# One denominator row moved from ScalarE to VectorE, and the last stage's two projections in separate loops

### What does this kernel compute?

```python
c_kv = h @ W_dkv + b_dkv; c_q = h @ W_dq + b_dq          # 1024 -> 128
k = c_kv @ W_uk + b_uk;   v = c_kv @ W_uv + b_uv         # per head 48, 64
q_base = c_q @ W_uq + b_uq; q_rot = c_q @ W_qr + b_qr; k_rot = h @ W_kr + b_kr
# rotary on 8 of the 16 rot columns; q = [q_base, q_rot], k = [k, k_rot]
attn = softmax(q k^T / 8); out = (attn @ v).reshape(..., 1024) @ W_o + b_o
x = layernorm(x + out)
w = round(W_ffn / s) * s,  s = max|W_ffn| / 7            # int4 simulated
x = layernorm(x + x @ w + bias + (x @ a) @ b)            # a, b: rank 16
```

### Which lines change?

Two edits. First, the second denominator row of a head pair is copied by VectorE, as the first of its three copies at a boundary; ScalarE keeps the other row. Second, the last stage's tail takes the form that the tails of the other stages have: all four blocks of the first projection, then all four of the second, with one buffer `tA`, the PSUM bank 7, and the second weights loaded into `wbuf` once the first weights have been used. Before, the last stage put each block's second projection right behind its first, with a second buffer `tA2` and second statistics cells in Vsb and the second weights loaded early into Ksb.

```diff
         def ep_start(PIDX2):
             lastG = PIDX2 * NKC + NKC - 1
             op_ = 512 * (PIDX2 % 2)
+            c2 = cp(bcast_sb[32:33, 0:512], PS[64:65, 2560:3072],
+                    waits=[("sPE", denb[lastG])] +
+                          ([("sDV", bcf_[PIDX2 - 1])] if PIDX2 > 0 else []))
             cp(oun_sb[0:64, op_:op_ + 512], PS[0:64, 2048:2560],
-               waits=[("sPE", denb[lastG])] +
-                     ([("qOD", norm_[PIDX2 - 2])] if PIDX2 > 1 else []))
+               waits=[("qOD", norm_[PIDX2 - 2])] if PIDX2 > 1 else [])
             e = cp(oun_sb[64:128, op_:op_ + 512], PS[0:64, 2560:3072])
             oune[PIDX2] = e["sDV"]
             c1 = act(bcast_sb[0:1, 0:512], PS[64:65, 2048:2560], AF.Copy,
                      waits=[("sPE", denb[lastG])] +
                            ([("sDV", bcf_[PIDX2 - 1])] if PIDX2 > 0 else []))
-            c2 = act(bcast_sb[32:33, 0:512], PS[64:65, 2560:3072], AF.Copy)
-            dnev[PIDX2] = c2["sAC"]
-            return e["sDV"], c2["sAC"]
+            dnev[PIDX2] = c1["sAC"]
+            return e["sDV"], c2["sDV"]
...
             wdma0 = dma("gpsimd", rden[PIDX2:PIDX2 + 1, 0:512], bcast_sb[0:1, 0:512],
-                        sem="qBC", waits=[("sAC", c2_dv)] +
+                        sem="qBC", waits=[("sAC", dnev[PIDX2])] +
                         ([("qOD", norm_[PIDX2 - 1])] if PIDX2 > 0 else []))
             wdma = dma("gpsimd", rden[PIDX2:PIDX2 + 1, 512:1024],
-                       bcast_sb[32:33, 0:512], sem="qBC")
+                       bcast_sb[32:33, 0:512], sem="qBC",
+                       waits=[("sDV", c2_dv)])
...
         def tail_gen(qt=qt, tau=tau):
...
-            if last_qt:
...
-                    d = dma("gpsimd", Ksb[:, 2048 * cp_:2048 * (cp_ + 1)],
-                            wf_p[:, 2048 * cp_:2048 * (cp_ + 1)], sem="qWF",
...
             for sub in range(4):
...
-                            if sub == 3 and half == 1 and not last_qt:
+                            if sub == 3 and half == 1:
                                 st["wbuf_free"][cp_] = m["sPE"]
                                 t2lds[cp_] = dma(
                                     "gpsimd", wbuf[:, 2048 * cp_:2048 * (cp_ + 1)],
...
-                if last_qt:
-                    for _ in t2_sub_gen(sub, ctxL):
-                        yield
-            if not last_qt:
-                bb = dma("gpsimd", bbuf[:, :], dr["b_ffn"].partition_broadcast(128),
-                         sem="qBB", waits=[("sDV", st["bbuf_free"])])
...
-                xlds[0] = issue_xld(0)
-                xlds[1] = issue_xld(1)
-                for sub in range(4):
-                    for _ in t2_sub_gen(sub, ctxS):
-                        yield
+            bb = dma("gpsimd", bbuf[:, :], dr["b_ffn"].partition_broadcast(128),
+                     sem="qBB", waits=[("sDV", st["bbuf_free"])])
+            st["bf_ld"] = bb["qBB"]
...
+            xlds = {0: issue_xld(0), 1: issue_xld(1)}
+            for sub in range(4):
...
+                if sub + 2 <= 3:
+                    xlds[sub + 2] = issue_xld(sub + 2)
+                od = dma("scalar", out_d[tau + 128 * sub:tau + 128 * (sub + 1), :],
+                         tA[:, :], sem="qO", waits=[("sDV", st["ln_out"])])
```

More of the change, by code:

```diff
@@ L218, in build_program @@
               "qCw", "qX", "qO", "qH0", "qH1", "qTH0", "qTH1", "qB0", "qB1", "qB2", "qB3", "qBB", "qBC", "qOD", "qOL",
-              "qRp0", "qRp1", "qRp2", "qRp3", "qRp4", "qRp5", "qRp6", "qRp7", "qWF",
+              "qRp0", "qRp1", "qRp2", "qRp3", "qRp4", "qRp5", "qRp6", "qRp7",
               "qCVa", "qCVb", "qCVc", "qCVd", "qCVe",
@@ L812, in build_program, with ln_chain_gen @@
         tau = 512 * qt
-        def ln_chain_gen(prev_dv, par, buf=None, cells=None):
-            bA = tA if buf is None else buf
-            c1_, c2_, cm_, cv_, cr_ = cells if cells else (st1, st2, stm, stv, str_)
+        def ln_chain_gen(prev_dv, par):
             sqd = h2[:, 1024 * par:1024 * (par + 1)]
-            s1 = red(c1_[:, :], bA[:, :], ALU.add, waits=[("sDV", prev_dv)])
-            sq = tt(sqd, bA[:, :], bA[:, :], ALU.mult,
+            s1 = red(st1[:, :], tA[:, :], ALU.add, waits=[("sDV", prev_dv)])
+            sq = tt(sqd, tA[:, :], tA[:, :], ALU.mult,
                     waits=[("sDV", prev_dv)])
             yield
-            s2 = red(c2_[:, :], sqd, ALU.add, waits=[("sDV", sq["sDV"])])
+            s2 = red(st2[:, :], sqd, ALU.add, waits=[("sDV", sq["sDV"])])
             tail_state["sq_free"] = s2["sDV"]
-            m1 = ts(cm_[:, :], c1_[:, :], float(np.float32(1.0 / 1024.0)), ALU.mult,
+            m1 = ts(stm[:, :], st1[:, :], float(np.float32(1.0 / 1024.0)), ALU.mult,
                     waits=[("sDV", s1["sDV"])])
             yield
-            v0 = ts(cv_[:, :], c2_[:, :], float(np.float32(1.0 / 1024.0)), ALU.mult,
+            v0 = ts(stv[:, :], st2[:, :], float(np.float32(1.0 / 1024.0)), ALU.mult,
                     waits=[("sDV", s2["sDV"])])
-            ms = tt(c1_[:, :], cm_[:, :], cm_[:, :], ALU.mult,
+            ms = tt(st1[:, :], stm[:, :], stm[:, :], ALU.mult,
                     waits=[("sDV", m1["sDV"])])
             yield
-            vv = tt(cv_[:, :], cv_[:, :], c1_[:, :], ALU.subtract,
+            vv = tt(stv[:, :], stv[:, :], st1[:, :], ALU.subtract,
                     waits=[("sDV", ms["sDV"]), ("sDV", v0["sDV"])])
@@ L835, in ln_chain_gen @@
             yield
-            l1 = act(c2_[:, :], cv_[:, :], AF.Ln, bias=eps_sb[:, 0:1],
+            l1 = act(st2[:, :], stv[:, :], AF.Ln, bias=eps_sb[:, 0:1],
                      waits=[("sDV", vv["sDV"])])
-            l2 = act(cr_[:, :], c2_[:, :], AF.Exp, scale=-0.5,
+            l2 = act(str_[:, :], st2[:, :], AF.Exp, scale=-0.5,
                      waits=[("sAC", l1["sAC"])])
             yield
-            n1 = ts(bA[:, :], bA[:, :], cm_[:, 0:1], ALU.subtract,
+            n1 = ts(tA[:, :], tA[:, :], stm[:, 0:1], ALU.subtract,
                     waits=[("sDV", vv["sDV"]), ("sAC", l2["sAC"])])
             yield
-            n2 = ts(bA[:, :], bA[:, :], cr_[:, 0:1], ALU.mult,
+            n2 = ts(tA[:, :], tA[:, :], str_[:, 0:1], ALU.mult,
                     waits=[("sDV", n1["sDV"])])
@@ L851, in tail_gen @@
             x1w_s = [0, 0, 0, 0]
-            last_qt = qt == NQT - 1
             bb = dma("gpsimd", bbuf[:, :], dr["b_o"].partition_broadcast(128),
@@ L868, in tail_gen @@
             t2lds = {}
-            if last_qt:
[L870 to L882, removed]
-                    d = dma("gpsimd", Ksb[:, 2048 * cp_:2048 * (cp_ + 1)],
-                            wf_p[:, 2048 * cp_:2048 * (cp_ + 1)], sem="qWF",
[L885 to L888, removed]
-                    yield
[L890 to L942, removed]
-                    yield
[L944 to L964, removed]
-                               x1T2[:, 1024 * par + 128 * c:1024 * par + 128 * (c + 1)],
-                               rhs, waits=w2, start=(c == 0), stop=False)
-                        if c % 2 == 1:
-                            if sub == 3 and half == 1 and qt + 1 < NQT:
-                                st["wbuf_free"][cp_] = m["sPE"]
-                                if st["wpre"] is None:
-                                    st["wpre"] = {}
-                                st["wpre"][cp_] = dma(
-                                    "gpsimd", wbuf[:, 2048 * cp_:2048 * (cp_ + 1)],
-                                    wo_p[:, 2048 * cp_:2048 * (cp_ + 1)],
-                                    sem=qB[cp_],
-                                    waits=[("sPE", m["sPE"])])[qB[cp_]]
-                            yield
-                    m = mm(BKx, zb_sb[0:32, 0:128],
-                           bpad_sb[0:32, 512 * half:512 * (half + 1)],
-                           start=False, stop=True)
-                    st["lora_done"] = m["sPE"]
-                    e1w = [("sPE", m["sPE"]), ("qBB", ctx["bfld"]),
-                           (qTH[par], st["h2_qh"][par])]
-                    if st[ctx["tAq"]] and half == 0:
-                        e1w.append(st[ctx["tAq"]])
-                    e1 = tt(tAx[:, 512 * half:512 * (half + 1)], BKx,
-                            h2[:, 1024 * par + 512 * half:1024 * par + 512 * (half + 1)],
-                            ALU.add, waits=e1w + ([("sDV", e1d)] if e1d else []))
-                    e1d = e1["sDV"]
-                    st[ctx["bkfree"]] = e1["sDV"]
-                    yield
-                st["x1T_free"][par] = m["sPE"]
-                e2 = tt(tAx[:, :], tAx[:, :], ctx["bbuf"][:, :], ALU.add,
-                        waits=[("sDV", e1d), ("qBB", ctx["bfld"])])
-                if ctx["bbuf"] is bbuf:
-                    st["bbuf_free"] = e2["sDV"]
-                yield
-                for _ in ln_chain_gen(e2["sDV"], par, tAx, ctx["cells"]):
-                    yield
-                st["h2_free"][par] = st["sq_free"]
```

(123 more changed lines are left out.)

### What did one profiled run look like?

The page is one execution under the profiler, slowest core; times in us unless marked ns, Lnnn a source line. Parts: engine busy times, 40 slices in busy tenths (PEclk is TensorE's granted clock), DMA queues, the critical chain, the costliest instruction groups (busy, mean ns, idle before and its releaser), DMA issues.

```text
span 3208.6 us, 40181 instructions; the slowest of 8 cores (3175.4 to 3208.6 us)
## 1 busy us (share of the span) xinstructions
PE 2521.4 (79%) x10584; PEld 790.9 (25%) x10584; DVE 1150.9 (36%) x1482; ACT 2194.5 (68%) x2481; POOL 231.4 (7%) x393
## 2 busy tenths in 40 slices
PE   2456669999788978888889888988898888988433
PEld 1222312222222222222222222222222222222111
DVE  1356212123343334324332443244424342444243
ACT  1233359988678967787789777976798679887400
POOL 4000000000000000000000000000000000000000
PEclk6666679999899989998999999998999899999766
DMA  7322230001212121211120212021201220122101
GB/s 112 110 92 84 76 76 24 18 23 48 69 44 67 35 83 37 71 34 66 60 70 31 68 59 72 24 73 51 79 26 50 72 75 30 47 71 87 57 33 46
DMA packets 89939, 188.44 MB, mean 59 GB/s; under 512 B 20579, under 2 KB 50532, under 8 KB 89476
## 3 DMA queue, kind: packets, MB, share of 16 engines
q1 hardware_dynamic: 44292, 82.81, 8.9%
q0 software_dynamic: 31616, 77.88, 8.5%
q10 hardware_dynamic: 13824, 25.17, 2.1%
HBM read 144.65 MB, written 51.64 MB: 61 GB/s over the span
## 4 chain that ended last, share of the span: by engine, by line
PE 55%; DVE 13%; ACT 10%; DMA 10%; issue 9%; POOL 1%; DVEq 0%; SPq 0%; ACTq 0%; POOLq 0%
PE PS L237 52%; ACT Psb L249 5%; DVE bcast_sb L280 3%; DVE tA L254 3%; PE PS L243 2%; ACT bcast_sb L249 2%; ACT wkr_sb L249 2%; DMA bcast_sb<-rden 2%; DMA h<-x_scr 1%; DVE h L254 1%; DMA h<-h 1%; DMA x_scr<-tA 1%; DMA rotq_scr<-c0s_sb 1%; DVE Vsb L254 1%; POOL Vsb L284 1%
## 5 line engine op out<-in xcount | busy, mean ns | idle before, releaser
L249 ACT ACTIVATE Psb<-PS 128x1024 bf16<-128x1024 f32 x1536 | 1518.7, 1042 | 369.1 <-PE PS L237 353.2
L237 PE MATMUL PS<-Psb,Vsb 128*65 128x512 bf16 x3072 | 1006.0, 411 | 111.8 <-ACT bcast_sb L249 98.1
L237 PE MATMUL PS<-Qsb,Ksb 64*128 64x512 bf16 x4096 | 831.3, 399 | 95.5 <-ACT Psb L249 70.7
L249 ACT ACTIVATE wkr_sb<-PS 128x1024 bf16<-128x1024 f32 x512 | 534.2, 1043 | 114.2 <-PE PS L237 110.8
L237 PEld LDWEIGHTS PS<-Qsb,Ksb 64*128 64x128 bf16 x4096 | 221.6, 93 | 965.7 <-issue 963.1
L237 PEld LDWEIGHTS PS<-Psb,Vsb 128*65 128x65 bf16 x3072 | 221.4, 112 | 487.3 <-issue 487.3
L237 PE MATMUL PS<-wkr_sb,Vsb 128*65 128x512 bf16 x1024 | 329.3, 404 | 2.6 <-ACT wkr_sb L249 2.6
L280 DVE RECIPROCAL bcast_sb<-bcast_sb 128x512 f32<-128x512 f32 x64 | 214.4, 3350 | 262.7 <-DMA bcast_sb<-rden 262.6
L254 DVE TENSOR_TENSOR tA<-PS,h 128x512 f32<-128x512 f32 x120 | 82.9, 690 | 521.7 <-PE PS L237 493.4
L276 DVE CAST oun_sb<-PS 64x512 bf16<-64x512 f32 x128 | 87.3, 682 | 433.4 <-PE PS L237 431.3
L243 PE MATMUL PS<-ident_sb,h 128*128 128x128 f32 x512 | 108.8, 372 | 150.5 <-DMA h<-x_scr 86.2
(11 more groups left out here) (100 smaller groups left out, 1413.0 us busy)
## 6 DMA issues: line engine op xcount, KB each, us to landing
h<-h SPq DMA_DIRECT2D x64, 512.0 KB, 4.3
wbuf<-wo_p POOLq DMA_DIRECT2D x32, 512.0 KB, 6.1
bcast_sb<-rden POOLq DMA_DIRECT2D x128, 128.0 KB, 2.9
x_scr<-tA POOLq DMA_DIRECT2D x32, 512.0 KB, 3.0
h<-x_scr SPq DMA_DIRECT2D x32, 512.0 KB, 3.8
wbuf<-wf_p POOLq DMA_DIRECT2D x28, 512.0 KB, 5.6
out<-tA ACTq DMA_DIRECT2D x28, 512.0 KB, 2.8
o_dram<-oun_sb ACTq DMA_DIRECT2D x64, 128.0 KB, 1.7
```

The lines of the kernel that those rows point to most:

```text
L237: e.matmul(o, l, r, start=s1, stop=s2, tile_position=t, skip_group_check=k)),
L249: e.activation(o, i, f, scale=sc, bias=b)),
```

### How long did it take before?

| what | value |
|---|---|
| time, median of 2 runs | 3202.49 us (3200.33 to 3204.64) |
| the profiled execution: its time / span of its slowest core | 3210.13 us / 3208.6 us |
| spans of the 8 cores | 3175.4 to 3208.6 us |
| mean granted TensorE clock, slowest core | 0.876 of full speed |
| busy: TensorE matmul / ScalarE / VectorE | 79% / 68% / 36% of the span |
| chain that ended last | TensorE 55%, VectorE 13%, ScalarE 10%, DMA 10%, issue 9% |
| granted clock 2700 to 2800 us / 3050 to 3100 us | 0.98 / 0.64 |
| TensorE busy in the same stretches | 91.4 of 100 us / 19.5 of 50 us |

### What was expected?

Bounds: TensorE in attention, waiting at head-pair boundaries for copies, and a serial chain through VectorE, TensorE and DRAM in the last stage. 3202 + 27 (boundaries) - 25 (last stage) gave about 3204 us, range 3177 to 3232 us.

### Did it help?

Run time stayed within half a per cent, down by 0.44%.

| | before | after |
|---|---|---|
| time, median | 3200.69 us (19 runs) | 3187.61 us (20 runs) |
| ratio after / before | | 0.9956, 95% interval 0.9944 to 0.9969 |
| profiled execution, its time / span of its slowest core | 3210.13 / 3208.6 us | 3199.28 / 3197.7 us |
| spans of the 8 cores, mean | 3190.7 us | 3175.0 us |
| mean granted clock, medians of the two dies | 0.881, 0.884 | 0.888, 0.883 |

The changed kernel is 0.44% faster, some 14 us (10 to 18 by the interval). I had forecast 3204 us against 3202 us before, with a range of 3177 to 3232 us. The time lies in the range, but the direction was missed: I expected no difference. In some executions the cores of one die or of both are granted a lower clock and the time is longer; the ratios leave these executions out, the medians do not.

A forecast was written before the change was run, and what follows sets the result against it.

The forecast's parts named there:

- The last stage in periods of a serial chain: Last stage: first projection repeats each 16.8 us, second each 21.2 us; 149 us in all, 25 us less.
- No loss or gain in the last pair of attention: Last head pair: no term given; of weight loads, only that those into wbuf arrive under the last layer norm.
- At a boundary the wait moves from ScalarE to VectorE: Boundary between head pairs: VectorE's three copies of about 0.70 us end 0.37 us later than the wait before.
- The sum of the boundaries, 27 us: All 63 head-pair boundaries: longer waits lose 23 to 38 us, say 27.
- ScalarE's saved 0.6 us are not used: Boundaries: exps wait for TensorE's scores, so the 0.6 us that ScalarE saves brings nothing.
- The way to the slower side, a granted clock that falls more often: Boundaries: longer gaps drop TensorE's clock at 20 more, some 2 us each, giving 3245 us; slower by over 2%: 0.07.

The follow-up runs named there:

- a run with 301 us: Kernel before with the denominator row moved to VectorE and a second, unread row copy added on ScalarE: 3231.46 us, ratio 1.0083.

### Why was the prediction wrong?

The main cause of the measured outcome, 14 us faster, is the last stage's order: with the first projections of all four blocks ahead of all four second ones, the stretch behind attention fell by 30 us (200.7 to 170.8 us with this edit alone). It outweighed the row on VectorE, which cost some 20 us, and the removal of the early weight loads gave 7 us on top. The forecast had +27 for the row, -25 for the order and nothing for the loads, +2 in all. Its miss of 16 us is made up of three parts of like size and one direction: 7 us for the loads, 5 us for the order, 5 to 6 us for the row. The time lay in the range because the range was wide, not because errors cancelled. Point by point:

- **The last stage in periods of a serial chain: right, mis-sized by 5 us.** The forecast put the first projection at 16.8 us a block, limited by the store of tA, the second at 21.2 us, limited by VectorE's in-order work, 149 us in all. Measured were 17.1, 20.6 and 147.5 us. The term was -25 since the stretch before was taken as four times its first block (43.6 us, 174.5 in all); the blocks took 43.6, 44.2, 45.3 and 43.9 us, 177 in all. 2.5 us of the error lie there and 1.6 us in the new chain. Read all periods of a chain that has only four.

- **No loss or gain in the last pair of attention: the step that failed.** The forecast said of the weight loads only where their replacement would hide, not what the early ones did where they stood, so it had no term for them. In the kernel before, the broadcast of the last but one pair's denominators waited in GpSimd's queue behind a weight load that itself waited 4.0 us for the load ahead of it, and ScalarE's queue stood for 5.3 us. With only these loads moved behind attention the ratio was 0.9970 (0.9953 to 0.9988; medians 3192.86 and 3200.65 us), and the last pair fell from 38.4 to 31.3 us. The trace before showed it: the last pair was 38 us long, against 33.4 to 34.6 us for the pairs that close the other stages.

- **At a boundary the wait moves from ScalarE to VectorE: right.** The forecast said that three copies of 0.70 us would end 0.37 us after ScalarE's two rows had ended. TensorE's idle time before the accumulations rose from 111.8 to 139.0 us over 63 boundaries, 0.43 us each; with the row back on ScalarE it was 111.8 us again. In the boundaries shown, 0.38 us of the longer wait is the later end, and 0.11 us is that TensorE started 0.26 us behind VectorE's last copy and 0.15 us behind ScalarE's. With the row moved and nothing else the time was 1.0081 of before (1.0048 to 1.0114).

- **The sum of the boundaries, 27 us: too large, since the forecast took the longer wait for the loss.** The idle time before the accumulations grew by just that, 27.2 us, but the 62 pairs grew by only 21.1 us. TensorE's idle time before the score matmuls fell by 11 us in exchange and before the other matmuls by 3 us, so its idle time grew by 13 us; its busy time grew by 8 us. The forecast had no term for the fall. In the boundary shown the next exp was done while TensorE still waited for the copies; that the exps get ahead in this way and spare TensorE waits later is likely, but no run isolates it.

- **ScalarE's saved 0.6 us are not used: not shown, and probably not quite so.** The forecast said that the exps wait for TensorE's scores, so that freeing ScalarE brings nothing. With a second copy that kept ScalarE busy the ratio was 1.0083 instead of 1.0081, equal within 10 us; but TensorE was idle for 11 us longer in the 62 pairs, 4.4 us of it before the accumulations, where that is clear of noise. Still, most of the fall before the scores stayed (89.5 to 82.0 us, and 78.1 without the second copy), so the freed time is not its main cause.

- **The way to the slower side, a granted clock that falls more often: did not come.** The forecast priced 20 further falls at 2 us each, 40 us, a price that no row gave. Between the first and the last boundary the clock fell 68 times on a core before and 68 or 69 times after (means of eight cores). The time below full clock was 297 us before and 321 us after, which may be a part of the 8 us of longer busy time; a run with 301 us lost the same 22 us in its pairs.

Why a single row costs VectorE as much as 64 rows is in the changed kernel's own rows: 686 ns for 1x512, 684 ns for 64x512. The Trainium skill, "VectorE: DVE Perf Modes", section "Why `tensor_reduce` can't reduce along partition axis", says that each partition is an independent pipeline and the data stream along the free dimension; the two durations agree. The queue's stall agrees with the Trainium skill as well: "Perfetto Trace Analysis", section "Tensor Engine Instruction (MATMUL, LD_WEIGHTS)", calls ScalarE, VectorE and GpSimd strict first-in first-out, and in the trace before the broadcast is issued 0.5 us after the load that had waited 4.0 us, while in the changed kernel the broadcast waited only 1.63 us, for its own data.

### What carries over to other kernels?

When work moves from one engine to another at a join, the price is read from who ends last afterwards: a row of 0.59 us on ScalarE became a copy of 0.69 us ahead of VectorE's 1.40 us of copies, and what ScalarE saved did not make up for it. The longer wait at the join is not the whole account either: here it was 27 us, TensorE's other waits gave 14 us back, and the stretch grew by 21 us. When two runs are to show that a change is worth nothing, compare the idle times too, for equal times can hide a difference in granted clock. A prefetch that waits for another one, put into an in-order queue that also carries small urgent transfers, can cost more than it hides; look at what stands behind it in that queue. In a stage with nothing beside it, order the work so that a round trip through DRAM of one block passes under the compute of the others: that was 30 of 200 us here.

### What was not expected of the hardware?

The four early loads ran on a queue that was otherwise nearly idle, and two of them waited there for the load ahead, for 5.8 and 4.0 us (issued at 2965.67 and 2978.29); yet they lengthened the last pair by 7 us (38.4 against 31.3 us), through two in-order queues in series: GpSimd's, where the broadcast stood, and ScalarE's, where the store stood ahead of the exps. Further, the pairs at the start of a stage, which have almost no background work, got faster in the changed kernel (34.2 to 32.6 us, mean of seven pairs on eight cores) and the pairs behind them slower (34.6 to 36.0 us); the short stretches of lower granted clock had moved from the one to the other (4.5 to 0.8 us in a pair at the start of a stage, 0.7 to 3.2 us in the pair behind it). Why they fall where they do was not looked into.
